# Turning the row maxima over with fp32r products against an identity, in a cross-attention and FFN kernel

## What was changed

`nmax` becomes fp32r and 128 columns wide per token tile, zeroed once. The maxima of a unit's two heads go to columns `u % 2` and `64 + u % 2`, the rest stays zero. An ordinary fp32r product of each [128, 128] slice with an fp32r copy of the identity turns it over, so each head's row lands in its own half of the 128 partitions. ScalarE copies all 128 rows to a single `nmax_t`, and the DMA and its semaphore go. `pick` selects row `u % 2` of each half.

```diff
-        nmax, nmax_t = sb("nmax", [P, TT, 2 * GROUP]), sb("nmax_t", [P, 2, TOK], F32R)
+        nmax, nmax_t = sb("nmax", [P, TT, P], F32R), sb("nmax_t", [P, TOK], F32R)
+        ident_r = sb("ident_r", [P, P], F32R)
...
-                def max_rows(g):
-                    sp.wait_ge(maxt_done, g + 1)
-                    sp.dma_start(nmax_t[DH:DH + 2 * GROUP, g % 2, :].bitcast(F32),
-                                 nmax_t[0:2 * GROUP, g % 2, :].bitcast(F32)).then_inc(m_in, 16)
...
                 def max_transpose(g):
                     pe.wait_ge(max_done, GROUP * (g + 1))
                     for j in range(TT):
-                        last = nc.tensor.transpose(pg[0:2 * GROUP, 0, j * P:(j + 1) * P], nmax[:, j, :], ident[:, :])
+                        last = nc.tensor.matmul(pg[:, 0, j * P:(j + 1) * P], nmax[:, j, :], ident_r[:, :], start=True, stop=True)
                     last.then_inc(maxt_mm, 1)
...
                     if s % GROUP == 0:
-                        pe.wait_ge(m_in, 16 * (s // GROUP + 1))
+                        pe.wait_ge(maxt_done, s // GROUP + 1)
...
-                             (k_h[:, p, :], q_l[:, at, :]), (pick[:, s % GROUP, :], nmax_t[:, s // GROUP % 2, :]))
+                             (k_h[:, p, :], q_l[:, at, :]), (pick[:, s % GROUP, :], nmax_t[:, :]))
...
                 def max_hi(g):
-                    if g < 2:
-                        act.wait_ge(pick_set, 2)
                     act.wait_ge(maxt_mm, g + 1)
-                    nc.scalar.activation(nmax_t[0:2 * GROUP, g % 2, :], pg[0:2 * GROUP, 0, :], ACT.Identity).then_inc(maxt_done, 1)
+                    nc.scalar.activation(nmax_t[:, :], pg[:, 0, :], ACT.Identity).then_inc(maxt_done, 1)
...
-                for h in range(2):
-                    r = slice(h * DH, (h + 1) * DH)
-                    nc.vector.memset(nmax_t[r, :, :].bitcast(F32), 0.0).then_inc(pick_set, 1)
+                nc.vector.memset(nmax[:, :, :].bitcast(F32), 0.0).then_inc(nmax_set, 1)
+                nc.vector.tensor_copy(ident_r[:, :], ident[:, :]).then_inc(nmax_set, 1)
+                dve.wait_ge(nmax_set, 2)
...
-                    ones_at = ident[r, h * (DH + 1):h * (DH + 1) + 2 * GROUP:2]
+                    ones_at = ident[r, h * DH:h * DH + GROUP]
...
-                    at = 2 * (u % GROUP)
-                    nc.vector.tensor_reduce(nmax[:, :, at:at + 2], pg[:, :, :].rearrange("p i (j h k) -> p (i j) h k", j=TT // 2, h=2),
+                    at = u % GROUP
+                    nc.vector.tensor_reduce(nmax[:, :, at:at + DH + 1:DH], pg[:, :, :].rearrange("p i (j h k) -> p (i j) h k", j=TT // 2, h=2),
                                             axis=AX.X, op=ALU.max, negate=True).then_inc(max_done, 1)
```

More of the change, by code:

```diff
@@ L388, in part2 @@
         kg_in, k_in, v_in = ([sem(f"{n}{i}") for i in range(2)] for n in ("kg_in", "k_in", "v_in"))
-        pick_set, kg_set, v_set = sem("pick_set"), sem("kg_set"), sem("v_set")
+        pick_set, kg_set, v_set, nmax_set = sem("pick_set"), sem("kg_set"), sem("v_set"), sem("nmax_set")
         xr_in, x1_out = [sem(f"xr_in{j}") for j in range(TT)], [sem(f"x1_out{j}") for j in range(TT)]
-        m_in = sem("m_in")
         xh_done, xl_done = sem("xh_done"), sem("xl_done")
@@ L517, in _ @@
                         load_v(b, 1)
-                    g = maxima_group(s)
-                    if g is not None:
-                        max_rows(g)
                     if s == UNITS - AHEAD:
@@ L625, in _ @@
                     if s == 0:
-                        pe.wait_ge(pick_set, 4)
+                        pe.wait_ge(pick_set, 2)
                         pe.wait_ge(v_set, 2)
```

## The computation

```python
def xattn(q_in, k_in, v_in, key_mask, Wq, bq, Wk, bk, Wv, bv, Wo, bo):
    qw = (q_in @ Wq + bq).reshape(B, M, 16, 64)
    kw = (k_in @ Wk + bk).reshape(B, N, 16, 64)
    vw = (v_in @ Wv + bv).reshape(B, N, 16, 64)
    a = einsum('bmhd,bnhd->bhmn', qw, kw) / sqrt(64)
    a = softmax(where(key_mask, a, -inf))
    return einsum('bhmn,bnhd->bmhd', a, vw).reshape(B, M, 1024) @ Wo + bo

def ffn(x):                       # xr, xk: x mixed with the row before it
    r = sigmoid(xr @ W_r.T)
    return r * (square(relu(xk @ W_k.T)) @ W_v.T)

x = x + xattn(layernorm(x), ctx, ctx, mask, ...)
x = x + ffn(layernorm(x))
```

## Baseline

| | |
|---|---|
| time before, median of 3 runs | 1909.94 us (1909.59 to 1910.62) |
| profiled execution, its own time | 1906.17 us |
| its span | 1904.4 us |
| TensorE products busy | 1818.6 us, 95% |
| TensorE weight loads busy | 1432.7 us, 75% |
| VectorE busy | 1326.8 us, 70% |
| ScalarE busy | 1151.4 us, 60% |
| GpSimd busy | 954.3 us, 50% |
| from 100 to 1280 us: TensorE products busy | 1152.40 of 1180 us |

### Profiler output for the unedited kernel

One profiled execution on the slowest core, in us unless ns is written; L12 is line 12 of the kernel. 1 busy time (PEld: TensorE's weight loads), 2 busy tenths in 40 slices (PEclk: granted clock), 3 DMA queues, 4 the chain that ended last, 5 costly groups with the idle time before them and its releaser, 6 DMA issues. The chain is left out here.

```text
span 1904.4 us, 23852 instructions
## 1 busy us (share of the span) xinstructions
PE 1818.6 (95%) x8720; PEld 1432.7 (75%) x8720; DVE 1326.8 (70%) x1944; ACT 1151.4 (60%) x1735; POOL 954.3 (50%) x732
## 2 busy tenths in 40 slices
PE   6789999999999999999999999986999999999999
PEld 5567777777777777777777777765777778878877
DVE  5567677677676676776776766656768868868855
ACT  4376776776776767767767767664544544544542
POOL 2246666566566566666666666661232332332322
PEclk9899999999999999999999999998999999999999
DMA  8700101311201211012032011032111211211101
GB/s 271 247 21 10 61 29 46 95 40 51 67 18 51 80 49 62 29 40 68 27 97 67 18 51 40 13 128 89 45 45 45 89 45 45 81 52 45 67 23 45
DMA packets 89093, 118.42 MB, mean 62 GB/s; under 512 B 24592, under 2 KB 37264, under 8 KB 88976
## 3 DMA queue, kind: packets, MB, share of 16 engines
q1 hardware_dynamic: 84368, 108.49, 17.8%
q10 hardware_dynamic: 4608, 8.39, 1.2%
HBM read 74.40 MB, written 41.94 MB: 61 GB/s over the span
## 5 line engine op out<-in xcount | busy, mean ns | idle before, releaser
L762 POOL TENSOR_TENSOR e_l<-e,e_h 128x512 fp32r<-128x512 f32 x256 | 342.7, 1359 | 425.3 <-ACT e_h L695 425.3
L824 DVE TENSOR_REDUCE nmax<-pg 128x8 f32<-128x1024 f32 x128 | 156.3, 1221 | 238.4 <-PE pg L567 238.2
L49 PE MATMUL pq<-x_h,wq_h 128*128 128x512 f32 x512 | 215.2, 420 | 23.4 <-DVE x_l L813 23.4
L49 PE MATMUL py<-wo_h,o_h 128*128 128x512 f32 x500 | 205.3, 411 | 4.9 <-POOL o_l L766 4.9
L51 PE MATMUL pq<-x_h,wq_l 128*128 128x512 f32 x512 | 201.7, 394 | 0.0
L50 PE MATMUL pq<-x_l,wq_h 128*128 128x512 f32 x512 | 201.4, 393 | 0.0
L50 PE MATMUL py<-wo_l,o_h 128*128 128x512 f32 x500 | 198.2, 396 | 0.0
L51 PE MATMUL py<-wo_h,o_l 128*128 128x512 f32 x500 | 198.1, 396 | 0.0
L766 POOL TENSOR_TENSOR o_l<-o,o_h 128x512 fp32r<-128x512 f32 x128 | 165.6, 1294 | 22.6 <-ACT o_h L711 22.6
L779 POOL TENSOR_TENSOR xr<-stage,xr 128x512 f32<-128x512 f32 x124 | 159.7, 1288 | 22.4 <-ACT stage L717 22.3
L49 PEld LDWEIGHTS pq<-x_h,wq_h 128*128 128x128 f32 x512 | 96.4, 188 | 87.0 <-issue 65.6
(11 more groups left out here) (198 smaller groups left out, 4782.7 us busy)
## 6 DMA issues: line engine op xcount, KB each, us to landing
rows<-in_x_dram SPq DMA_DIRECT2D x16, 1024.0 KB, 5.8
xr<-in_x_dram SPq DMA_DIRECT2D x64, 256.0 KB, 2.8
x_scratch<-xr SPq DMA_DIRECT2D x64, 256.0 KB, 2.0
out_dram<-res SPq DMA_DIRECT2D x15, 1024.0 KB, 5.1
x<-x_scratch SPq DMA_DIRECT2D x12, 1024.0 KB, 7.6
rows<-x_scratch SPq DMA_DIRECT2D x4, 1024.0 KB, 7.9
wraw<-in_L_xattn_Wk_dram SPq DMA_DIRECT2D x2, 1024.0 KB, 9.3
wraw<-in_L_xattn_Wv_dram SPq DMA_DIRECT2D x2, 1024.0 KB, 8.0
```

The costliest lines, as they stand in the source:

```text
L49: nc.tensor.matmul(out, w_h, x_h, start=first, stop=False)
L762: nc.gpsimd.tensor_tensor(e_l[:, h, :], e32[:, h, :], e_h[:, h, :], ALU.subtract).then_inc(el_done, 1)
L824: nc.vector.tensor_reduce(nmax[:, :, at:at + 2], pg[:, :, :].rearrange("p i (j h k) -> p (i j) h k", j=TT // 2, h=2), axis=AX.X, op=ALU.ma ...
```

## Expected

The prediction took TensorE's own stream to bound the attention part. Its terms, +1 to +4 us for the turnings less the savings at the start, summed to -1.5 to +1.5 us; with some lag it said 1911 us, range 1905 to 1941.

## Timing with the edit

The edit hardly moved the run time (-0.42%).

The kernel after took 1900.93 us (median of 6 runs, 1899.66 to 1902.25) against 1908.89 us for the kernel before (6 runs, 1907.07 to 1910.62). The ratio is 0.9958, 95% interval [0.9946, 0.9971]: faster by about 8 us. The profiled executions took 1899.66 and 1906.17 us, 6.5 us apart, with spans of 1897.9 and 1904.4 us. What follows splits those 6.5 us. The other 1.5 us of the 8 are not split: the profiled execution of the kernel before was faster than all six of its timed ones, of which the fastest took 1907.07 us.

What follows compares the result with a forecast made beforehand.

Steps and rivals of the forecast that it cites:

- The group of four turnings: TensorE, attention part, one group per two head pairs, 64 in all: forecast at 0.46, perhaps 0.50 us, against 0.44.
- The argument from the guard's fp32r products: TensorE's new turnings: the guard's four, with 256 moving columns, take 0.63 us, so a new one starts every 0.115 us.
- +1 to +4 us: TensorE's stream in the attention part: each group of turnings costs 0.02 to 0.06 us more, 64 times.
- The sum: The forecast's total of TensorE's added group cost and the savings at the start: -1.5 to +1.5 us.
- 1.46 us for the DMA: Start of the attention part: the first scores' wait of 1.46 us for the DMA goes away.
- the second term: VectorE, ahead of the first query products: two memsets of 0.91 us become one half as wide and a copy, about -1 us.
- The DMA and ScalarE's copy are off the path in the stream: Attention part: both lie beside twelve output products and are not waited for, except once at the start.
- with some lag behind the wider loads: TensorE's wider weight loads: some lag behind them, added to the sum of -1.5 to +1.5 us to say 1911 us.
- The rival: TensorE's turnings: narrow fp32r products at a quarter rate, four 0.93 us, +31 us, 1941 us; no own chance, slower 0.43.

## Looking back

### Why the prediction was wrong

The forecast was 1911 us, in a range of 1905 to 1941, with 0.15 for faster. The kernel took 1900.93 us against 1908.89, ratio 0.9958 [0.9946, 0.9971].

The gain is not the turning's. It has two causes of about the same size. Of the 6.5 us between the two profiled executions, 3.1 come from the query products of the attention part, which start closer together because the new tiles shifted where nmax_t and the tiles behind it lie in SBUF. Another 3.7 come from the start of that part (2.2 up to the first guard, for VectorE's shorter first work and for query products at the higher clock, and 1.5 for the DMA that is no longer waited for), less 0.3 us by which the part began later.

The first cause was tested with unused bytes alone, which moved nmax_t and the tiles behind it together: xr and stage in both kernels, and in the kernel after the fp32r identity too. In the kernel after, 64 bytes lengthened the stretch from the first scores to the last from 1168.0 to 1170.8 us. In the kernel before, 448 bytes shortened it from 1171.1 to 1168.5 us. Which of these tiles it is stays open, and so do some tenths of the 3.1 us.

- **The group of four turnings would cost 0.46 to 0.50 us instead of 0.44: right to 0.01 us.** It costs 0.45. The argument from the guard's fp32r products (0.115 us apart with 128 stationary and 256 moving columns) gave the right interval, since 128 stationary columns hold the new ones at 0.11 us. With 4 stationary columns, in the kernel before, the same fp32r products start 0.06 us apart, and that kernel took 1900.73 us, ratio 0.9956 [0.9941, 0.9971], with the DMA and the memsets still in it. Its weight loads take 85 ns where those of the new turning, with 128 columns, take 190. The Trainium skill, "TensorE: Matmul & The Clock Gate", section "LDWEIGHTS (loading the stationary operand)", says that a load's time goes by its columns; the trace agrees in direction, 85 against 190 ns.
- **"+1 to +4 us" on TensorE's stream: this is the step that failed.** The group's own share was next to nothing (0.45 against 0.44 us). The sum put the rest of the stream at nothing, without a reason, and the rest became 3.1 us shorter: the twelve query products behind each unit's scores take 2.612 us from first to twelfth start instead of 2.636, 128 times, though no line of the diff touches them. The shifted tiles do it, by the two runs with unused bytes. Neither the fp32r turning nor the missing DMA does it. With transposes put back in the kernel after the stretch is 1168.5 us. With the DMA put back there the twelve still take 2.612 us in every unit but the first.
- **The start, 1.46 us for the DMA and "about -1 us" for VectorE's memsets: mechanism right, the second term too small.** The DMA gave 1.49 us. VectorE's part gave 2.2: TensorE's wait for it is 1.3 us shorter, and the other 0.9, for which the sum had no term, come from the last four of the first twelve query products, which ran at 2.4 GHz instead of 1.2. With two memsets of the old size added to the kernel after, the first guard came 2.9 us later, all twelve again at the lower clock, and the kernel took 1904.58 us, ratio 0.9976 [0.9967, 0.9986]. The share of the clock is in part luck of an execution. Of the four traces with the short wait three had it (5.5 us from the first query product to the first guard); in the fourth, with transposes put back, all twelve started at the lower clock (6.2 us). The four traces with the long wait had none of it (6.4 us).
- **The DMA and ScalarE's copy are off the path in the stream: right.** With the DMA and its wait put back, TensorE waited for it once, 1.49 us, and the clock was lower for the products right behind. ScalarE's copy of 128 rows takes 592 ns instead of 570.
- **1911 us out of a sum of -1.5 to +1.5:** the extra microsecond "with some lag behind the wider loads" had no row. No lag showed: from the group's start to the second product behind it there are 0.68 us instead of 0.67.
- **The rival, a quarter of the rate for narrow fp32r products (1941 us): false here.** It held the upper end of the range and most of the chance for slower. Four fp32r products of 128 moving columns start 0.06 us apart with 4 stationary columns. The Trainium skill, "TensorE: Matmul & The Clock Gate", section "Back-to-back issue gap", gives 134 cycles for 128 moving columns at the higher clock, for a single product without the load in front of it. At 2.4 GHz that makes 56 ns as an estimate; the 60 to 63 ns measured behind short loads of 4 columns are near it, and the 0.11 us with 128 stationary columns are not.

### What to carry to other kernels

When TensorE is the limit and hardly waits, count what a change does to the stationary columns of short products: fp32r products of 128 moving columns were cheap with 4 stationary columns (0.29 us for a group) and as dear as the old transposes with 128 (0.45). The cheap turning and the better place of the tiles were not tried together. When a buffer changes its size, note where every tile behind it comes to lie, and test the same shift with unused bytes alone before giving the gain to the edit. Work on another engine ahead of a part's first product is on the path, and a microsecond there can count for more than one while the clock is low: 1.9 us more of waiting cost 2.9.

### What the runs showed of the hardware

- Moving tiles within SBUF changed TensorE's pace. With nmax_t and the tiles behind it 96 bytes past a multiple of 128, the query products behind the scores had a median interval of 231 ns. With 32 bytes the interval was 227 ns. This was seen in both kernels, with nothing else edited. The query products read other tiles, which did not move, and from the first scores product of a unit to its first query product the time, summed over the units, is 163.8 us in both kernels; the extra time lies in the third to tenth intervals behind. Whether nmax_t does it, or xr or stage, is not shown. Nor does the place alone settle the pace: with fp32r products of 4 stationary columns in the kernel before, at 96 bytes, the units of the second tile took 2.620 us and those of the last 2.648.
- fp32 transposes of 128 moving columns start 0.11 us apart whether 4 or 128 columns are stationary, with weight loads of 84 and 140 ns. fp32r products start 0.06 us apart with 4 and 0.11 with 128.
- The first query products ran 0.43 us apart at the 1.2 GHz level and 0.23 apart at 2.4 GHz. With a wait for VectorE of about 3 us before them the last of the twelve ran at the higher level in three of four traces, and with one of over 4 us in none of four.
